# Gram blocks in sample order instead of feature order, in a recommendation tower with pairwise interactions

## The diff under test

`d_feat` keeps its 864 elements per partition but turns their order: before, 27 features of 32 samples each, so that the blocks of four samples were written with a step of 32 elements; after, 32 samples of 27 features each, so that the same blocks are 108 elements in a row. The block transpose then reads the 32 samples of one feature with a step of 27 elements, where it read them in a row before. `d_samp` and all behind it are as they were, and no operation is added or removed.

```diff
--- before.py
+++ after.py
@@ -78,7 +78,7 @@
         AW = (NF + SHIFTS) * NF
         arena = sb("arena", [P, max(AW + NF * FP, STAGE * H1)])
         w_stage = arena[:, 0:STAGE * H1].rearrange("p (s n) -> p s n", s=STAGE)
-        d_feat = arena[:, 0:NF * FP].rearrange("p (g t) -> p g t", t=FP)
+        d_feat = arena[:, 0:NF * FP].rearrange("p (t g) -> p t g", g=NF)
         full = arena[:, 0:AW].rearrange("p (g f) -> p g f", f=NF)
         d_samp = arena[:, AW:AW + NF * FP].rearrange("p (g f) -> p g f", f=FP)
         h1 = arena[:, AW:AW + H1]
@@ -431,7 +431,7 @@
                         act.wait_ge(pack_done, c)
                 for j in range(Q):
                     a = FP * j
-                    d = d_feat[a:a + FP, :, q * Q:(q + 1) * Q].rearrange("p g t -> p t g")
+                    d = d_feat[a:a + FP, q * Q:(q + 1) * Q, :]
                     nc.scalar.mul(d, gram[q % 2][a:a + FP, :, 0, a:a + NF], 0.5).then_inc(gram_half, 1)
 
             def pack(c):
@@ -543,7 +543,7 @@
                 if not (isinstance(c, int) and c == 0):
                     dve.wait_ge(h2_done, c)
                     dve.wait_ge(y_done, c)
-                nc.vector.transpose(d_samp.rearrange("p g f -> p (g f)"), d_feat.rearrange("p g t -> p (g t)")).then_inc(d_turned, 1)
+                nc.vector.transpose(d_samp, d_feat.rearrange("p t g -> p g t")).then_inc(d_turned, 1)
                 dve.wait_ge(d_turned, c + 1)
                 for a, n in ((0, NF), (NF, SHIFTS)):
                     nc.vector.tensor_tensor(full[:, a:a + n, :], d_samp[:, 0:n, 0:NF],
```

## The computation

```python
e = stack([tbl_f[ids[:, f]] for f in range(27)], axis=1)      # (2048, 27, 128)
interactions = einsum('bfd,bgd->bfg', e, e)
flat = interactions[:, TRIU_I, TRIU_J]                        # 351 products, k=1
h = concatenate([e.reshape(2048, -1), flat, dense_ctx], axis=1)
h = maximum(h @ W_top1 + b_top1, 0)                           # 3823 -> 512
h = maximum(h @ W_top2 + b_top2, 0)                           # 512 -> 256
y = h @ W_top3                                                # 256 -> 1
```

## The kernel as it stood

| | |
|---|---|
| three runs | 592.71, 595.58, 596.40 us; median 595.58 us |
| profiled execution | 597.93 us, span 596.1 us |
| busy | PE 535.3 us (90%), DVE 427.1 us (72%), ACT 366.9 us (62%), POOL 414.8 us (70%) |
| mean granted TensorE clock | 0.983 |
| TensorE waiting for x_split of VectorE (L241) | 27.8 us, 34 times |
| TensorE waiting for evictions of VectorE (L269) | 2.4 us, 3 times |
| chain that ended last | PE 60%, DVE 15%, ACT 12%, issue 8%, DMA 3% |

### Its profile

The page is one execution under the profiler, slowest core; times in us unless marked ns, Lnnn a source line. Parts: engine busy times, 40 slices in busy tenths (PEclk is TensorE's granted clock), DMA queues, the critical chain, the costliest instruction groups (busy, mean ns, idle before and its releaser), DMA issues.

```text
span 596.1 us, 9652 instructions
## 1 busy us (share of the span) xinstructions
PE 535.3 (90%) x2689; PEld 490.8 (82%) x2689; DVE 427.1 (72%) x799; ACT 366.9 (62%) x745; POOL 414.8 (70%) x436
## 2 busy tenths in 40 slices
PE   1878989998999999899999989899999989988776
PEld 0767989898998989798898979799898979977664
DVE  6885858587685868777685867868585876849491
ACT  6995657375656747465665747565674756566561
POOL 6777777777777777777777777777777777776000
PEclk9998999999999999999999999999999999989896
DMA  7882122211212122221212121121211222121000
GB/s 218 263 242 62 53 52 54 56 53 50 55 53 54 52 51 53 52 52 51 54 53 51 52 54 53 49 54 53 54 53 50 53 53 53 50 54 50 1 2 1
DMA packets 24530, 37.60 MB, mean 63 GB/s; under 512 B 12864, under 2 KB 13776, under 8 KB 24512
## 3 DMA queue, kind: packets, MB, share of 16 engines
q0 software_dynamic: 13824, 28.34, 18.0%
q1 hardware_dynamic: 10688, 9.05, 5.2%
HBM read 37.35 MB, written 0.01 MB: 63 GB/s over the span
## 4 chain that ended last, share of the span: by engine, by line
PE 60%; DVE 15%; ACT 12%; issue 8%; DMA 3%; SPq 0%; DVEq 0%
PE acc L256 13%; PE acc L257 10%; PE acc L258 10%; PE gram L269 9%; ACT x_split L414 8%; PE x_turned_bank L241 8%; DVE x_split L516 7%; DMA arena<-in_w_dram 3%; DVE arena L549 3%; DVE arena L546 3%; PE acc L288 2%; PE acc L289 2%; PE acc L292 2%; DVE arena L538 1%; PE misc L299 1%
## 5 line engine op out<-in xcount | busy, mean ns | idle before, releaser
L222 POOL DMA_INDIRECT rows<-in_tbl_dram,idx x432 | 414.6, 960 | 133.6 <-issue 116.7
L435 ACT ACTIVATE arena<-gram 32x108 f32<-32x108 f32 x512 | 188.1, 367 | 34.0 <-PE gram L269 22.9
L256 PE MATMUL acc<-w_high,x_split 128*128 128x512 f32 x432 | 201.3, 466 | 3.0 <-DVE x_split L516 3.0
L538 DVE TENSOR_TENSOR arena<-gram,arena 32x108 f32<-32x108 f32 x512 | 188.2, 368 | 7.6 <-ACT arena L435 1.2
L516 DVE TENSOR_TENSOR x_split<-x_turned_bank,x_split 128x512 fp32r<-128x512 f32 (+1 forms) x112 | 128.9, 1151 | 88.4 <-ACT x_split L414 88.2
L257 PE MATMUL acc<-w_low,x_split 128*128 128x512 f32 x432 | 173.9, 403 | 0.0
L258 PE MATMUL acc<-w_high,x_split 128*128 128x512 f32 x432 | 173.0, 400 | 0.0
L414 ACT CAST x_split<-x_turned_bank 128x512 fp32r<-128x512 f32 (+1 forms) x112 | 117.5, 1049 | 55.1 <-PE x_turned_bank L241 54.9
L256 PEld LDWEIGHTS acc<-w_high,x_split 128*128 128x128 f32 x432 | 130.7, 303 | 9.2 <-DVE x_split L516 6.2
L257 PEld LDWEIGHTS acc<-w_low,x_split 128*128 128x128 f32 x432 | 134.8, 312 | 0.3
L258 PEld LDWEIGHTS acc<-w_high,x_split 128*128 128x128 f32 x432 | 131.9, 305 | 0.6
(11 more groups left out here) (42 smaller groups left out, 281.0 us busy)
## 6 DMA issues: line engine op xcount, KB each, us to landing
arena<-in_w_dram SPq DMA_DIRECT2D x27, 256.0 KB, 3.6
rows<-in_tbl_dram,idx POOLq DMA_INDIRECT x432, 2.5
packed<-in_dense_ctx_dram SPq DMA_DIRECT2D x64, 2.0 KB
arena<-in_w_tail_dram SPq DMA_DIRECT2D x2, 256.0 KB, 4.0
arena<-in_W_top_dram SPq DMA_DIRECT2D x2, 256.0 KB, 4.0
idx<-in_ids_dram SPq DMA_DIRECT2D x16, 13.5 KB, 1.7
arena<-in_w_tail_dram SPq DMA_DIRECT2D x1, 224.0 KB
b<-in_b_top_dram SPq DMA_DIRECT2D x1, 128.0 KB, 3.3
```

What stands on the lines that cost most here:

```text
L222: nc.gpsimd.indirect_dma_start(rows[:, slot, :], None, t[f"tbl_{f}"], bass.IndirectOffsetOnAxis(ap=idx[par][:, f:f + 1], axis=0),).then_in ...
L256: nc.tensor.matmul(acc[par][:, :], xh, w1h[:, f, :], start=f == 0, stop=False)
L435: nc.scalar.mul(d, gram[q % 2][a:a + FP, :, 0, a:a + NF], 0.5).then_inc(gram_half, 1)
L538: ins = nc.vector.tensor_tensor(d, gram[q % 2][a:a + FP, :, 1, a:a + NF], d, ALU.add)
```

## On the chip

Slower: a run takes 2.6% more time than it did.

The changed kernel takes 610.47 us (median of four runs, 608.22 to 611.63) against 595.35 us, a ratio of 1.0256 with a 95% interval of 1.0212 to 1.0301: slower by 15.1 us. The profiled execution has a span of 608.5 us, 12.4 us above that of before, and a mean granted TensorE clock of 0.972.

A forecast was written before the change was run, and what follows sets the result against it. The prediction took TensorE to bound the kernel over the batch, with a serial chain through the block transpose stalling it once per 128 samples; 595.6 + 10.6 - 2.7 gave about 603.5 us, range 592.5 to 609.5.

The forecast's parts named there:

- The direction: Whole kernel: slower by over 1% given 0.61, within 1% 0.33, faster by over 1% 0.06.
- the path: Once per 128 samples TensorE waits behind a serial chain through the block transpose to ScalarE's pack: sixteen waits, 12.0 us.
- the gain at the end: Last 37 us: cheaper evictions take 1.7 us from 6.1 us, perhaps 1 us more from TensorE's 2.4 us eviction waits.
- The evictions: 1024 Gram block evictions, almost wholly beside the chain TensorE waits for: about 267 instead of 368 ns each, 27% less.
- The price of the step: Block transpose's stepped read: 0.77 ns more for each of 864 elements, 0.66 us per transpose, 10.6 us for sixteen.

## Afterwards

### Why the change made the kernel slower, and where the prediction missed

The main cause is the block transpose's stepped read, on a path that TensorE waits for in every chunk. With that read alone put into the kernel before, the evictions untouched, it took 618.64 us against 595.91 us, 22.7 us more. About 14 us of that are the sixteen transposes themselves, 1.94 instead of 1.07 us; most of the rest is TensorE's granted clock, which fell behind the longer wait in about every other chunk. The faster evictions alone, with the transpose still reading in a row, took 588.51 us, 7.4 us less. The two nearly add up to the measured +15.1 us.

The forecast was slower, 603.5 us with a range of 592.5 to 609.5 us; measured were 610.47 us. The direction and the path were right, the range was missed, and three terms were off. That the time lies only 1 us outside the range is luck in part: the gain at the end was put 4.7 us too low, which hid half of a clock term of about 9 us that the sum did not have.

- *The path.* The prediction held that TensorE ends a wait on the pack (ScalarE's packing of the products) once in each of sixteen chunks, and that the block transpose is a full link of the chain that ends that wait. That is so: the total of this wait went from 12.0 to 23.8 us, and in a middle chunk from 0.51 to 1.34 us, 0.83 us for a transpose longer by 0.87 us.
- *The evictions.* The prediction held that they lie beside the path in the middle of the run, and become about 27% cheaper. Also so: they fell from 368 to 265 ns on VectorE (267 ns forecast) and from 367 to 256 ns on ScalarE, and with them alone the middle chunks kept their 34.2 us.
- *The price of the step.* The prediction took 0.66 us more for the transpose, 10.6 us in all, at the rate of the sums that read one source with a step of 32 elements. It was 0.87 us, 13.9 us in all. The rate was right for a step of 32: with features kept 32 apart the transpose took 1753 ns, 0.68 us more. The step of 27 costs a further 0.19 us, and the prediction carried a rate from one step to the other without allowing for the difference. The Trainium skill (SBUF — State Buffer, section "Door 1: The DMA port swizzle") says of 16-byte lines that "each access that crosses to a new line pays a penalty". With fp32, steps of 27 and of 32 elements both leave the line at each element, and both paid here: 1942 and 1753 ns against 1073 ns in a row. That 27 pays more than 32 is this case's measurement.
- *TensorE's clock.* This term, the largest that was missed, was not in the sum at all: the prediction counted a longer wait as just that long. But behind the longer idle stretches (about 1.34 us for the pack, then 0.94 us for x_split, where the kernel before idled 0.51 and 0.94 us) the granted clock fell to its lower level, 1.2 GHz, in six of thirteen middle chunks, and the products behind it started 0.43 instead of 0.23 us apart. Such a chunk took 36.5 instead of 35.0 us, 9.2 us in six. With four useless products put into the wait for the pack the clock stayed at its upper level, 2.4 GHz, all middle chunks took 35.0 to 35.1 us, and the kernel 601.44 us, 9.0 us less than the changed one. The Trainium skill (TensorE: Matmul & The Clock Gate, section "HAM oscillation — how this bites in real kernels") tells of a wait between bursts of products that throttles the engine anew so that the next burst starts at the lower clock. The six chunks agree, for waits on ScalarE and VectorE; in six of the other seven the waits were as long and the clock stayed up.
- *The gain at the end.* The prediction gave 2.7 us; the faster evictions alone gave 7.4 us. It priced the 6.1 us that evictions hold in the chain of the last 37 us, and allowed only 1 us ahead of that. But ahead of that, between 531 and 549 us, the chain of the kernel before runs through another 9.6 us of evictions, for example twelve in a row on VectorE between two splits, 4.43 us before and 3.36 us with the contiguous writes. At 27 to 28% less this part alone is worth about 2.6 us, an estimate from these lengths. The last two distances between transposes shrank by 3.7 and 3.6 us. About 1.5 us of the first is the clock again: nine products that ran 0.43 us apart in the profiled run of the kernel before (granted clock 0.51 from 525 to 528 us) ran 0.23 us apart with the fast evictions. TensorE's two waits ahead of them were the same in both, 0.33 and 1.21 us against 0.32 and 1.20 us. What brought the clock down there before was not tested, so the 7.4 us are not shown to be the evictions' alone.

With the measured sizes the sum is 13.9 for the transposes, 9.2 for the clock in the middle chunks and -7.4 for the evictions, 15.7 us; 15.1 us were measured. Why the clock falls in about every other chunk and not in each, behind waits of the same length, stays open.

### What to carry to other kernels

A layout serves its readers as well as its writers: count each reader's time by whether it lies on the path, not by how often it runs. Here 1024 cheaper writes, most of them beside the path (109.5 us of busy time saved on two engines), made the kernel 7.4 us faster, and sixteen dearer reads on the path made it 22.7 us slower. When a change lengthens a wait of TensorE, look at the granted clock and at the spacing of the products behind the wait: here a chunk paid 0.75 us for the wait itself, and 1.54 us more where the clock fell.

### What the hardware showed that was not expected

- The block transpose of 128 x 864 elements takes 1073 ns reading in a row, 1753 ns with a step of 32 elements and 1942 ns with a step of 27: the smaller step is the dearer one.
- Lengthening TensorE's wait for the pack from 0.51 to about 1.34 us, in front of a second one of 0.94 us, was enough for its clock to fall in six of thirteen middle chunks; with about 1.15 us (the step of 32, a single run) it fell in four of thirteen. Four products of 0.23 us each put into the wait kept it up in all thirteen.
